# A row of Wh1 through DRAM in place of a transpose on TensorE, with new orders for slots, ramp and drain

## The chip, the core and the metric

The kernel runs on one core of one Trainium2 chip. A core has five engines with a queue each: TensorE (PE, matmuls), VectorE (DVE), ScalarE (ACT), GpSimd (POOL) and SyncE (SP, which here issues every DMA). They run side by side and wait for each other through semaphores. Matmuls write to PSUM (8 banks); the other operands lie in SBUF. GpSimd does not touch PSUM. The metric is device time in microseconds for one execution, as the median of several; lower is better.

## The reference

Two layers over 128 graphs of 128 nodes with 512 features. LN is the layer norm without weights.

```python
# layer 0: attention with 8 heads of 64; the mask multiplies the scores
h      = relu(LN(x))
q,k,v  = h @ Wq.T + bq, h @ Wk.T + bk, h @ Wv.T + bv     # per head
scores = (q @ k.T) * 64**-0.5 * (adj + adj)
ctx    = softmax(scores, axis=-1) @ v
x      = x + ctx @ Wo.T + bo
# layer 1: graph attention
h   = relu(LN(x))
Wh  = h @ W
Wh1 = Wh @ a[:512];  Wh2 = Wh @ a[512:]
e   = leaky_relu(Wh1 + Wh2.T, 0.2)                # e[i, j] = Wh1[i] + Wh2[j]
att = softmax(where(adj > 0.5, e, -9e15), axis=1)
x   = x + elu(att @ Wh)
```

## The kernel before

One graph is one tile of 128 rows. To keep float32 precision with float16 matmuls, every operand is split into a high and a low float16 part, and a product is three matmuls per block: high by low, low by high, high by high (`split_product`, lines 699 to 706). The high part is made on ACT, the low part on DVE or POOL.

The stages of a graph u: norm and split of h (`norm_1`, `h1_low`), transpose of both parts by a DMA transpose (`turn_h1`); projections of q and k for a pair of graphs at once (`project_qk`, banks `ps_qk_a` and `ps_qk_b`), values (`values`, bank `ps_v`), scores (`scores`, two banks), mask, maximum and exponential (`scores_mask`, `scores_max`, `scores_exp`), division and split (`probs_over_sum`, `probs_high`, `probs_low`), transpose of the probabilities by DMA (`turn_probs`), `context` (bank `ps_d`), `o_product` (bank `ps_o`) and `residual`, second norm and split (`norm_2`, `h2_low`), DMA transpose (`turn_h2`), Wh (`wh_product`, bank `ps_wh`), two dot products of Wh with the halves of a on DVE (`times_a`), the edges and their softmax (`edges_relu`, `edges_bar`, `edges_leaky`, `edges_max`, `edges_exp`, `att_inverse`, `att_high`, `att_low`), `h_product` (again bank `ps_d`), ELU and the sum (`h_relu`, `h_exp`, `elu_and_x`, `result`), and the store of the result (`store_y`).

The edges need Wh1 along the row, while the dot product leaves it as a column, one number per partition. Before, `edges` (lines 814 to 824) turns the broadcast column into a 128x128 matrix with one transposing matmul against the identity, into a part of the bank of `values`; `edges_relu` (ACT) and `edges_leaky` (DVE) read it there, so `values` of the next graph waits for `edges_leaky`, and the next `times_a` waits for `edges`.

There is no planner at run time. Each engine has its own list of steps, in three parts: `ramp()`, `slot(t)` and `drain()`. `n.run` (lines 238 to 249) plays the ramp, the slots 3 to 7, a hardware loop whose body holds four slots, the rest of the slots up to t = 123, and the drain, which writes out the last four graphs' steps one by one. `slot(t)` works on several graphs at once: values of t + 1, projections for t, scores of t, context of t - 2, Wh of t - 3, edges of t - 4, `h_product` of t - 5. Order within an engine is the order of the list; a step that waits holds up all that stands behind it. SP's queue is one such list too: a wait there for one transfer's data delays the issue of all later transfers.

Buffers used in turn limit how far engines run ahead: `p_parts` and `pT` (split probabilities and their transpose) have one copy, `wh_hi` and `wh_lo` two, `wh1` one, `y` two.

## Time and profile before

| what | us |
|---|---|
| median of 3 runs (2034.13 to 2037.19) | 2036.38 |
| the profiled execution's own time | 2038.7 |
| its span, first to last instruction | 2036.9 |

The granted clock of PE over the span is 0.995 of full speed. Times inside a trace are counted from the span's start. A row of a timeline has the start in us, the duration in us, the engine, the line of the kernel, the operation, output and input, and how many it merges; in brackets, how long the engine had been idle and what ended that wait. A list by line has the busy time and the mean of one. A duration of a matmul includes its way through the array, beside which the next one already runs, so busy times of single lines overlap.

### The profile page before, as it was taken

Reading aid. Unit: us, or ns where it says so; the run is one execution under the profiler, and the core shown is the slowest. Engines: PE = TensorE matmul, PEld = TensorE weight load, DVE = VectorE, ACT = ScalarE, POOL = GpSimd, SP = SyncE. Lnnn points to the kernel's source line nnn. Section 1 sums busy time; section 2 is a strip of 40 time slices with the busy share of each in tenths; the row PEclk is TensorE's granted clock in tenths of the full one; section 3 lists DMA queues with packets and bytes.
Section 4 is the critical chain, followed back from the end, with each engine's and each line's share of the span. In section 5 each row is a group of like instructions: output and inputs, shape, how many; then the busy total and the mean of one; then the engine's idle time right before and its main releaser. Section 6 shows DMA issues by size and latency. Waiting matters only on the chain.

```text
span 2036.9 us, 54408 instructions
## 1 busy us (share of the span) xinstructions
PE 1992.2 (98%) x17423; PEld 1273.5 (63%) x17423; DVE 1757.8 (86%) x4152; ACT 1595.5 (78%) x4491; POOL 1404.1 (69%) x1416
## 2 busy tenths in 40 slices
PE   5999999999999999999999999999999999999996
PEld 4666666666666666666666666666666666666652
DVE  8888888888888888888888888888888888888885
ACT  5777887787787788878778878887877887787774
POOL 3776776777677677677767767767776776777673
PEclk9999999999999999999999999999999999999998
DMA  7456555555555555555555555555555555554543
GB/s 215 107 125 125 127 136 122 128 131 122 131 124 132 126 124 132 124 131 127 125 129 123 134 125 124 131 122 132 126 127 127 122 136 123 127 131 121 123 96 78
DMA packets 611642, 258.30 MB, mean 127 GB/s; under 512 B 545040, under 2 KB 561424, under 8 KB 610960
## 3 DMA queue, kind: packets, MB, share of 16 engines
q1 hardware_dynamic: 611600, 257.78, 53.9%
q8 instruction: 22, 0.36, 0.1%
q14 instruction: 20, 0.16, 0.0%
HBM read 89.92 MB, written 33.55 MB: 61 GB/s over the span
## 4 chain that ended last, share of the span: by engine, by line
PE 96%; DVE 2%; DMA 1%; issue 0%; ACT 0%; POOLq 0%; SPq 0%; POOL 0%; ACTq 0%; DVEq 0%
PE ps_qk_b L702 6%; PE ps_qk_a L702 5%; PE ps_qk_b L705 5%; PE ps_qk_a L705 5%; PE ps_qk_b L703 5%; PE ps_qk_a L703 5%; PE ps_o L702 5%; PE ps_v_edge L702 5%; PE ps_v_edge L705 5%; PE ps_v_edge L703 5%; PE ps_o L703 5%; PE ps_whh L702 5%; PE ps_whh L703 5%; PE ps_whh L705 5%; PE ps_o L705 5%; PE ps_scores L744 5%
## 5 line engine op out<-in xcount | busy, mean ns | idle before, releaser
L557 POOL TENSOR_TENSOR p_parts<-probs,p_parts 128x512 f16<-128x512 f32 x256 | 340.0, 1329 | 410.8 <-ACT p_parts L1018 410.6
L993 ACT ACTIVATE probs<-probs,neg_max 128x128 f32<-128x128 f32 x1024 | 396.2, 407 | 0.6 <-DVE neg_max L1353 0.6
L513 POOL TENSOR_TENSOR qk_lo<-qk,qk_hi 128x512 f16<-128x512 f32 x256 | 301.9, 1179 | 14.1 <-DVE qk_hi L1303 14.1
L542 POOL TENSOR_TENSOR probs<-probs,row_inv_scaled 128x512 f32<-128x512 f32 x256 | 262.0, 1044 | 0.8 <-DVE row_inv_scaled L1411 0.7
L1449 DVE SCALAR_TENSOR_TENSOR x<-ps_o,undo,x_res 128x512 f32<-128x512 f32 x128 | 96.1, 751 | 149.8 <-PE ps_o L705 146.6
L993 ACT ACTIVATION_READ_ACCUMULATOR probs<-probs,neg_max 128x1 f32 x1024 | 211.7, 207 | 0.0
L1293 DVE TENSOR_TENSOR h_parts<-h,h_parts 128x512 f16<-128x512 f32 x256 | 208.1, 813 | 3.0 <-ACT h_parts L1047 2.9
L951 ACT ACTIVATE edge_relu<-ps_v_edge,wh 128x128 f32<-128x128 f32 x128 | 47.0, 367 | 198.8 <-PE ps_v_edge L823 194.9
L702 PE MATMUL ps_o<-woT_lo,ctxT_hi 128*128 128x512 f16 x512 | 194.9, 381 | 5.5 <-DVE ctxT_lo L1295 5.5
L702 PE MATMUL ps_whh<-w1T_lo,h2T 128*128 128x512 f16 x512 | 195.0, 381 | 4.9 <-DMA h2T<-h_parts 4.9
L703 PE MATMUL ps_whh<-w1T_hi,h2T 128*128 128x512 f16 x512 | 195.1, 381 | 0.0
L703 PE MATMUL ps_o<-woT_hi,ctxT_lo 128*128 128x512 f16 x512 | 195.1, 381 | 0.0
L702 PE MATMUL ps_v_edge<-wvT_lo,h1T 128*128 128x512 f16 x512 | 194.1, 379 | 0.0
L703 PE MATMUL ps_v_edge<-wvT_hi,h1T 128*128 128x512 f16 x512 | 194.0, 379 | 0.0
L1333 DVE CUSTOM_DVE_ANT_0 scrap<-ps_whh,a_row,undo 128x512 f32<-128x512 f32 x256 | 188.7, 737 | 5.5 <-ACT wh_hi L1009 5.2
L1345 DVE SCALAR_TENSOR_TENSOR probs<-ps_scores,undo,adj_sb 128x512 f32<-128x512 f32 x256 | 179.6, 743 | 3.5 <-PE ps_scores L744 1.8
L573 POOL TENSOR_TENSOR y<-elu_x,relu_h 128x512 f32<-128x512 f32 x128 | 163.1, 1274 | 23.4 <-DVE elu_x L1464 7.5
L1018 ACT ACTIVATE p_parts<-probs 128x512 f16<-128x512 f32 x256 | 163.4, 638 | 0.2 <-POOL probs L542 0.2
L527 POOL TENSOR_TENSOR x_res<-x_res,bo_all 128x512 f32<-128x512 f32 x128 | 163.3, 1276 | 0.0
L1001 ACT ACTIVATE v_hi<-ps_v_edge 128x512 f16<-128x512 f32 x128 | 76.4, 597 | 107.9 <-PE ps_v_edge L705 107.9
L1353 DVE TENSOR_REDUCE neg_max<-probs 128x8 f32<-128x1024 f32 x128 | 156.1, 1220 | 4.2
L987 ACT ACTIVATE ctxT_hi<-ps_ctx_hout 128x512 f16<-128x512 f32 x128 | 76.4, 597 | 78.0 <-PE ps_ctx_hout L705 77.9
(129 smaller groups left out, 6204.3 us busy)
## 6 DMA issues: line engine op xcount, KB each, us to landing
x_norm<-in_x SPq DMA_DIRECT2D x128, 256.0 KB, 2.9
x_res<-in_x SPq DMA_DIRECT2D x128, 256.0 KB, 2.9
out<-y SPq DMA_DIRECT2D x128, 256.0 KB, 2.1
adj_sb<-in_adj SPq DMA_DIRECT2D x128, 128.0 KB, 2.1
h1T<-h_parts SPq DMA_TRANSPOSE x128, 3.3
pT<-p_parts SPq DMA_TRANSPOSE x128, 4.5
h2T<-h_parts SPq DMA_TRANSPOSE x128, 3.5
w_raw<-in_WkT SPq DMA_DIRECT2D x1, 1024.0 KB, 6.8
```

The lines of the kernel that those rows point to most:

```text
L513: nc.gpsimd.tensor_tensor(qk_lo[at], qk[:, f0:f0 + 2], qk_hi[at], ALU.subtract).then_inc(done, 1)
L527: nc.gpsimd.tensor_tensor(x_res[:, u % TURNS], x_res[:, u % TURNS], bo_all[:], ALU.add)\
L542: nc.gpsimd.tensor_tensor(probs[:, u % 2, heads], probs[:, u % 2, heads], row_inv_scaled[:, u % 2, heads].unsqueeze(2) .to_broadcast([P, H ...
L557: nc.gpsimd.tensor_tensor(p_parts[:, 1, heads], probs[:, u % 2, heads], p_parts[:, 0, heads], ALU.subtract).then_inc(p_lo_made, 1)
L702: pe.matmul(dst, a_hi(c), b_lo(c), start=(c == 0), stop=False)
L703: pe.matmul(dst, a_lo(c), b_hi(c), start=False, stop=False)
L705: mm = pe.matmul(dst, a_hi(c), b_hi(c), start=False, stop=(c == blocks - 1))
L993: ins = nc.scalar.activation(probs[:, u % 2, h], probs[:, u % 2, h], ACT.Exp, bias=neg_max[:, u % 2, h:h + 1], accum_out=row_sum[:, u % 2, ...
L1018: nc.scalar.activation(p_parts[:, 0, heads], probs[:, u % 2, heads], ACT.Copy)\
L1293: nc.vector.tensor_tensor(dst, src, hi, ALU.subtract).then_inc(done, 1)
L1333: nc.vector.tensor_tensor_reduce(out=scrap[:], in0=ps_wh[:], in1=a_row[:, half], scale=(undo[:, 3:4], undo[:, 6:7])[half], scalar=0.0, op0 ...
L1345: ins = nc.vector.scalar_tensor_tensor(out=probs[:, u % 2, j * 4:(j + 1) * 4], in0=ps_s[:, j * E:(j + 1) * E].rearrange("p (h s) -> p h s" ...
```

## The change

Wh1's row no longer comes from PE. `store_wh1` writes the column of 128 numbers to DRAM, and `load_wh1_row` reads it back as a row, the same for all 128 partitions, into `wh1_row` in SBUF; both are issued by SP, the load one slot after the store. `edges` is gone from PE, with its waits, and `edges_relu` and `edges_leaky` read `wh1_row`. `wh1` and the row have two copies. The buffers of Wh's parts go from two to four and those of the probabilities from one to two; the new ones lie in the place of the raw weights, which are used in the ramp alone. All five engines have new orders for ramp, slot and drain; `values` of t (before: t + 1) now opens PE's slot, and `o_product` and `wh_product` stand ahead of `h_product`. In the ramp `wo_bv` moves from behind a projection for graph 2 to ahead of the second projection.

```diff
-        wh1 = sb("wh1", [P, 1])
+        wh1 = sb("wh1", [P, 2])
+
+        wh1_row = sb("wh1_row", [P, 2, S])
...
+        def wh_hi_of(u):
+            if u % TURNS < 2:
+                return wh_hi[:, u % 2]
+            return place_of_weights(1)[:, (4 + u % 2) * E:(5 + u % 2) * E]
+
...
+        def place_of_weights(j):
+            return w_raw[:, j].rearrange("p c e -> p (c e)").bitcast(F16)
+
...
+            def store_wh1(u):
+
+                if has(u):
+                    sp.wait_ge(wh1_made, n(u + 1))
+                    sp.dma_start(wh1_rows[u % 2].rearrange("(p b) -> p b", b=1), wh1[:, u % 2:u % 2 + 1])\
+                      .then_inc(wh1_out[u % 2], 16)
+
+            def load_wh1_row(u):
+                if has(u):
+                    sp.wait_ge(wh1_out[u % 2], n(16 * (u // 2 + 1), 32))
+                    sp.dma_start(wh1_row[:, u % 2], wh1_rows[u % 2].rearrange("(a p) -> a p", a=1).to_broadcast([P, S]))\
+                      .then_inc(wh1_row_in[u % 2], 16)
...
             def slot(t):
-                for k in (1, 2, 7, -6):
+                for k in (1, 2, 7, -5):
                     n(t + k)
-                store_y(t - 6)
-                h2_split(t - 3)
-                load_x_res(t + 1)
-                turn_h2(t - 3)
                 h1_split(t + 4)
                 load_adj(t + 2)
                 turn_h1(t + 4)
+                load_wh1_row(t - 4)
                 probs_split(t - 1)
                 load_x_norm(t + 7)
                 turn_probs(t - 1)
+                store_wh1(t - 3)
+                h2_split(t - 2)
+                load_x_res(t + 1)
+                turn_h2(t - 2)
+                store_y(t - 5)
...
+                h2T_used(B - 5)
                 turn_h2(B - 3)
+                x_res_used(B - 5)
+                load_x_res(B - 1)
                 probs_split(B - 1)
                 turn_probs(B - 1)
+                store_y(B - 6)
+                load_wh1_row(B - 4)
+                store_wh1(B - 3)
+                h2_split(B - 2)
+                h2T_used(B - 4)
+                turn_h2(B - 2)
+                store_wh1(B - 2)
+                h2_split(B - 1)
+                h2T_used(B - 3)
+                turn_h2(B - 1)
+                load_wh1_row(B - 3)
                 store_y(B - 5)
-                h2_split(B - 2)
-                turn_h2(B - 2)
-                h2_split(B - 1)
-                turn_h2(B - 1)
+                store_wh1(B - 1)
+                load_wh1_row(B - 2)
                 store_y(B - 4)
+                load_wh1_row(B - 1)
                 store_y(B - 3)
                 store_y(B - 2)
...
             def slot(t):
+                probs_over_sum(t - 1, 1)
                 probs_low(t - 1, 0)
-                edges_bar(t - 4)
-                x_and_bias(t - 1)
                 probs_low(t - 1, 1)
                 qk_low_a(t)
+                x_and_bias(t - 1)
+                rstd_2(t - 2)
                 rstd_1(t + 5)
-                rstd_2(t - 2)
+                qk_low_b(t)
+                edges_bar(t - 4)
+                probs_over_sum(t, 0)
                 result(t - 5)
-                qk_low_b(t)
-                probs_over_sum(t, 0)
-                probs_over_sum(t, 1)
...
-            def edges(u, values_of):
-
-                if has(u):
-                    pe.wait_ge(wh1_made, n(u + 1))
-                    if has(values_of):
-                        pe.wait_ge(v_lo_made, n(values_of + 1))
-                    elif u >= 1:
-                        pe.wait_ge(leaky_made, n(u))
-
-                    pe.matmul(edge_ps, wh1[:, 0:1].to_broadcast([P, P]), ident[:], is_transpose=True,
-                              start=True, stop=True).then_inc(edge_psum, 1)
+                                  lambda c: wh_hi_of(u), lambda c: wh_lo_of(u), 1).then_inc(hout_psum, 1)
...
@@ -830,91 +883,84 @@
                 project_qk(-2, 2, qk_b_psum, qk_b_made)
                 project_qk(-2, 0, qk_a_psum, qk_a_made)
                 turn_largest(2)
+                wo_bv()
                 pair_turned(-1)
                 project_qk(-1, 2, qk_b_psum, qk_b_made)
                 project_qk(-1, 0, qk_a_psum, qk_a_made)
+                turn_largest(3)
                 pair_turned(0)
                 project_qk(0, 2, qk_b_psum, qk_b_made)
...
                 project_qk(0, 0, qk_a_psum, qk_a_made)
-                turn_largest(3)
-                scores(0)
-                values(0, edges_of=-1)
+                scores(1)
+                values(0)
                 pair_turned(1)
                 project_qk(1, 2, qk_b_psum, qk_b_made)
-                values(1, edges_of=-1)
-                scores(1)
+                values(1)
+                project_qk(1, 0, qk_a_psum, qk_a_made)
...
             def slot(t):
-                values(t + 1, edges_of=t - 5)
+                values(t)
+                o_product(t - 3)
+                wh_product(t - 4)
+                h_product(t - 6, context_of=t - 3)
                 pair_turned(t)
                 project_qk(t, 0, qk_a_psum, qk_a_made)
+                project_qk(t, 2, qk_b_psum, qk_b_made)
                 context(t - 2, h_of=t - 6)
                 scores(t)
-                project_qk(t, 2, qk_b_psum, qk_b_made)
-                edges(t - 4, values_of=t + 1)
-                h_product(t - 5, context_of=t - 2)
-                o_product(t - 2)
-                wh_product(t - 3)
...
-                wh_product(B - 5)
                 context(B - 3, h_of=B - 7)
                 o_product(B - 3)
-                edges(B - 5, values_of=-1)
                 h_product(B - 6, context_of=B - 3)
                 wh_product(B - 4)
                 context(B - 2, h_of=B - 6)
                 o_product(B - 2)
                 h_product(B - 5, context_of=B - 2)
-                edges(B - 4, values_of=-1)
                 wh_product(B - 3)
                 context(B - 1, h_of=B - 5)
-                edges(B - 3, values_of=-1)
                 o_product(B - 1)
+                wh_product(B - 2)
                 h_product(B - 4, context_of=B - 1)
-                wh_product(B - 2)
+                wh_product(B - 1)
                 h_product(B - 3, context_of=-1)
-                edges(B - 2, values_of=-1)
-                wh_product(B - 1)
-                edges(B - 1, values_of=-1)
                 h_product(B - 2, context_of=-1)
                 h_product(B - 1, context_of=-1)
...
             def edges_relu(u):
                 if has(u):
-                    act.wait_ge(edge_psum, n(u + 1))
+                    act.wait_ge(wh1_row_in[u % 2], n(16 * (u // 2 + 1), 32))
                     act.wait_ge(wh2_made, n(u + 1))
                     if u >= 1:
                         act.wait_ge(leaky_made, n(u))
-                    nc.scalar.activation(edge_relu[:], edge_ps, ACT.Relu, bias=wh2[:, u % 2:u % 2 + 1],
+                    nc.scalar.activation(edge_relu[:], wh1_row[:, u % 2], ACT.Relu, bias=wh2[:, u % 2:u % 2 + 1],
                                          scale=1.0 - ALPHA).then_inc(edge_relu_made, 1)
...
@@ -1004,18 +1050,20 @@
             def wh_high(u):
                 if has(u):
                     act.wait_ge(wh_psum, n(u + 1))
-                    if u >= 2:
-                        act.wait_ge(hout_psum, n(u - 1))
-                    nc.scalar.activation(wh_hi[:, u % 2], ps_wh[:], ACT.Copy, scale=2.0 ** -PROD_BITS)\
+                    if u >= TURNS:
+                        act.wait_ge(hout_psum, n(u - TURNS + 1))
+                    nc.scalar.activation(wh_hi_of(u), ps_wh[:], ACT.Copy, scale=2.0 ** -PROD_BITS)\
...
             def slot(t):
-                norm_1_high(t + 4)
+                edges_exp(t - 5)
+                probs_high(t - 1, 0)
+                evacuate_qk(t, 2, qk_b_psum, qk_b_lo_made, qk_b_made)
+                evacuate_qk(t, 0, qk_a_psum, qk_a_lo_made, qk_a_made)
+                values_high(t + 1)
                 att_high(t - 5)
-                context_high(t - 2)
-                evacuate_qk(t, 0, qk_a_psum, qk_a_lo_made, qk_a_made)
-                probs_high(t - 1, 0)
+                probs_high(t - 1, 1)
+                scores_exp(t)
+                wh_high(t - 3)
+                h_relu(t - 5)
+                h_exp(t - 5)
                 edges_relu(t - 4)
-                evacuate_qk(t, 2, qk_b_psum, qk_b_lo_made, qk_b_made)
-                h_relu(t - 5)
-                probs_high(t - 1, 1)
-                h_exp(t - 5)
-                scores_exp(t)
-                edges_exp(t - 4)
-                wh_high(t - 3)
+                norm_2(t - 2)
                 norm_1(t + 5)
-                values_high(t + 2)
-                norm_2(t - 2)
                 norm_2_high(t - 2)
+                norm_1_high(t + 5)
+                context_high(t - 1)
...
@@ -1325,11 +1375,13 @@
                         if u == 0:
                             dve.wait_ge(a_in, 32)
                         if u >= 1:
-                            dve.wait_ge(edge_psum, n(u))
                             dve.wait_ge(wh2_made, n(u))
+                        if u >= 2:
+
+                            dve.wait_ge(leaky_made, n(u - 1))
                     else:
                         dve.wait_ge(wh1_made, n(u + 1))
-                    dst, done = (wh2[:, u % 2:u % 2 + 1], wh2_made) if half else (wh1[:, 0:1], wh1_made)
+                    dst, done = (wh2[:, u % 2:u % 2 + 1], wh2_made) if half else (wh1[:, u % 2:u % 2 + 1], wh1_made)
                     nc.vector.tensor_tensor_reduce(out=scrap[:], in0=ps_wh[:], in1=a_row[:, half],
                                                    scale=(undo[:, 3:4], undo[:, 6:7])[half],
                                                    scalar=0.0, op0=ALU.mult, op1=ALU.add, accum_out=dst).then_inc(done, 1)
@@ -1375,7 +1427,7 @@
                     dve.wait_ge(edge_barred, n(u + 1))
-                    nc.vector.scalar_tensor_tensor(out=leaky[:], in0=edge_ps, scalar=ALPHA, in1=edge_relu[:],
+                    nc.vector.scalar_tensor_tensor(out=leaky[:], in0=wh1_row[:, u % 2], scalar=ALPHA, in1=edge_relu[:],
                                                    op0=ALU.mult, op1=ALU.add).then_inc(leaky_made, 1)
...
                 scale_of(0)
                 shifted(1, 0, rstd1, shift1, h1_made)
+                magnitude(1)
+                h1_low(1)
+                undo_factors(0)
+                low_parts(0, 0)
                 norm_1_stats(2)
-                undo_factors(0)
+                low_parts(0, 1)
                 norm_1_stats_done(2)
                 variance(2, 0, aggr1, var1)
-                h1_low(1)
-                magnitude(1)
+                scale_of(1)
+                norm_1_stats(3)
                 shifted(2, 0, rstd1, shift1, h1_made)
-                low_parts(0, 0)
-                norm_1_stats(3)
-                low_parts(0, 1)
-                scale_of(1)
+                undo_factors(1)
                 norm_1_stats_done(3)
...
             def slot(t):
-                row_inverse(t - 1)
-                shifted(t - 3, 1, rstd2, shift2, h2_made)
-                times_a(t - 4, 0)
+                wh_low(t - 4)
+                h2_low(t - 3)
+                h1_low(t + 4)
+                context_low(t - 2)
+                scores_mask(t)
+                att_inverse(t - 5)
+                scores_max(t)
+                high_part(t, 0, qk_a_made, qk_a_hi_made)
+                residual(t - 2)
+                att_low(t - 5)
+                norm_2_stats(t - 2)
+                norm_2_stats_done(t - 2)
                 norm_1_stats(t + 5)
                 norm_1_stats_done(t + 5)
-                values_low(t + 1)
-                wh_low(t - 4)
-                h2_low(t - 3)
-                times_a(t - 4, 1)
-                context_low(t - 2)
-                att_low(t - 5)
-                high_part(t, 0, qk_a_made, qk_a_hi_made)
-                h1_low(t + 4)
-                scores_mask(t)
-                scores_max(t)
-                edges_leaky(t - 4)
-                edges_max(t - 4)
-                residual(t - 2)
-                variance(t + 5, 0, aggr1, var1)
-                norm_2_stats(t - 2)
-                norm_2_stats_done(t - 2)
-                barred_pairs(t)
                 high_part(t, 2, qk_b_made, qk_b_hi_made)
                 variance(t - 2, 1, aggr2, var2)
+                variance(t + 5, 0, aggr1, var1)
+                times_a(t - 3, 0)
+                values_low(t + 1)
+                shifted(t - 2, 1, rstd2, shift2, h2_made)
+                times_a(t - 3, 1)
+                shifted(t + 5, 0, rstd1, shift1, h1_made)
                 elu_and_x(t - 5)
-                shifted(t + 5, 0, rstd1, shift1, h1_made)
-                att_inverse(t - 4)
+                row_inverse(t)
+                edges_leaky(t - 4)
+                barred_pairs(t)
+                edges_max(t - 4)
```

## Rows read from the trace of the kernel before

**Rows 1.** The page, busy us, share of the span and instructions of each engine.

```profile
PE 1992.2 (98%) x17423; PEld 1273.5 (63%) x17423; DVE 1757.8 (86%) x4152; ACT 1595.5 (78%) x4491; POOL 1404.1 (69%) x1416
```

**Rows 2.** Table by stage: window, its us, busy us of each engine, clock, DMA.

```profile
1000.00:1463.40 463.40, 463.40 (x4082) 297.52 (x4081) 404.20 (x961) 370.31 (x1051) 326.97 (x331) 1.00 0.54 127
```

**Rows 3.** List of PE's waits: us in total, times, longest; the first of eleven.

```profile
PE ps_whh L686 <- DVE largest L1261: 11.0, 1, 11.0
```

**Rows 4.** List by line of PE: busy us, mean ns, idle before.

```profile
L823 PE MATMUL ps_v_edge<-ident,wh 128*128 128x128 f32 x128 | 35.1, 274 | 2.7 <-DVE wh L1333 1.8 <-DVE v_lo L1295 0.9
```

**Rows 5.** Timeline of PE in the loop: edges, h_product, first matmuls of Wh and values.

```profile
1006.28 0.27 PE L823 MATMUL ps_v_edge<-ident,wh 128*128 128x128 f32 x1
1006.39 0.38 PE L702 MATMUL ps_ctx_hout<-wh_lo,att_hi 128*128 128x512 f16 x1
...
1009.63 0.38 PE L702 MATMUL ps_whh<-w1T_lo,h2T 128*128 128x512 f16 x1
...
1012.22 0.38 PE L702 MATMUL ps_v_edge<-wvT_lo,h1T 128*128 128x512 f16 x1
...
1027.66 0.38 PE L702 MATMUL ps_v_edge<-wvT_lo,h1T 128*128 128x512 f16 x1
```

**Rows 6.** DMA issues: KB each, median us from issue to landing.

```profile
adj_sb<-in_adj SPq DMA_DIRECT2D x128, 128.0 KB, 2.1
...
bo_row<-in_bo SPq DMA_DIRECT2D x1, 256.0 KB, 7.7
b_col<-in_bias_columns SPq DMA_DIRECT2D x1, 6.0 KB, 2.3
```

**Rows 7.** Timeline of DVE: four rows of the loop, one of the ramp.

```profile
1020.32 0.68 DVE L1293 TENSOR_TENSOR h_parts<-h,h_parts 128x512 f16<-128x512 f32 x1
...
1032.56 1.00 DVE L1293 TENSOR_TENSOR h_parts<-h,h_parts 128x512 f16<-128x512 f32 x1
...
1035.42 0.43 DVE L1303 CAST qk_hi<-qk 128x512 f16<-128x512 f32 x1
...
1040.78 0.75 DVE L1449 SCALAR_TENSOR_TENSOR x<-ps_o,undo,x_res 128x512 f32<-128x512 f32 x1 [1.23 <-PE ps_o L705]
...
55.19 1.31 DVE L1303 CAST qk_hi<-qk 128x512 f16<-128x512 f32 x1
```

**Rows 8.** The ramp: timelines of DVE, PE, POOL; L695 from the chain of waits.

```profile
19.95 0.69 DVE L1359 BATCH_NORM_STATS2 stats<-x_norm 128x6 f32<-128x512 f32 x1
...
21.96 0.37 PE L702 MATMUL ps_qk_b<-h1T,wkT_hi 128*128 128x256 f16 x1 [2.71 <-DVE wkT_lo L1277]
...
30.33 0.27 PE L702 MATMUL ps_qk_b<-h1T,wqT_hi 128*128 128x256 f16 x1 [0.55 <-DVE wqT_lo L1277]
...
58.62 3.44 PE ps_o L695 x8
...
66.18 0.39 PE L702 MATMUL ps_v_edge<-wvT_lo,h1T 128*128 128x512 f16 x1
...
28.95 2.73 POOL L513 TENSOR_TENSOR qk_lo<-qk,qk_hi 128x512 f16<-128x512 f32 x1 [4.95 <-DVE qk_hi L1303]
...
32.86 1.16 POOL L513 TENSOR_TENSOR qk_lo<-qk,qk_hi 128x512 f16<-128x512 f32 x1 [1.17 <-DVE qk_hi L1303]
```

**Rows 9.** Timeline of PE in the drain: values(B-3), last scores, last Wh, last h_product.

```profile
1939.01 0.38 PE L702 MATMUL ps_v_edge<-wvT_lo,h1T 128*128 128x512 f16 x1
...
1974.50 0.23 PE L744 MATMUL ps_scores<-qk_lo,qk_hi 64*128 64x128 f16 x2
...
2018.43 0.61 PE L702 MATMUL ps_whh<-w1T_lo,h2T 128*128 128x512 f16 x1 [2.90 <-DMA h2T<-h_parts]
...
2029.38 0.61 PE L702 MATMUL ps_ctx_hout<-wh_lo,att_hi 128*128 128x512 f16 x1 [3.24 <-DVE att_lo L1295]
```

**Rows 10.** Timeline of the last graph: Wh1's accumulator is read, edges_relu starts.

```profile
2025.02 0.08 DVE L1333 DVE_READ_ACCUMULATOR2_ANT wh<- 128x1 f32 x1
2025.99 0.37 ACT L951 ACTIVATE edge_relu<-ps_v_edge,wh 128x128 f32<-128x128 f32 x1 [1.67 <-DVE wh L1333]
```

More of the change, by code:

```diff
@@ L186, in preln_gnn_two_layers @@
         p_lo_made = sem("p_lo_made")
-        p_turned = sem("p_turned")
+        p_turned = [sem(f"p_turned{j}") for j in range(2)]
         ctx_psum = sem("ctx_psum")
@@ L587, in ramp @@
                 qk_low_a(0)
-                rstd_1(6)
                 probs_over_sum(0, 0)
@@ L1633, in drain @@
+                h2_low(B - 5)
+                context_low(B - 4)
+                wh_low(B - 6)
+                times_a(B - 6, 1)
+                edges_leaky(B - 7)
                 edges_max(B - 7)
-                row_inverse(B - 3)
-                shifted(B - 5, 1, rstd2, shift2, h2_made)
-                elu_and_x(B - 8)
+                residual(B - 4)
+                row_inverse(B - 1)
                 att_inverse(B - 7)
-                scores_mask(B - 2)
-                scores_max(B - 2)
@@ L1653, in drain @@
+                shifted(B - 4, 1, rstd2, shift2, h2_made)
+                elu_and_x(B - 7)
+                times_a(B - 5, 1)
+                wh_low(B - 5)
+                h2_low(B - 4)
+                context_low(B - 3)
+                edges_leaky(B - 6)
                 edges_max(B - 6)
-                elu_and_x(B - 7)
-                scores_mask(B - 1)
-                shifted(B - 4, 1, rstd2, shift2, h2_made)
                 att_inverse(B - 6)
-                scores_max(B - 1)
-                context_low(B - 3)
```

593 lines of the change are left out of this document (305 added, 288 removed).

## The prediction

> **What bounds the kernel now.** I read the busy shares first: TensorE (PE) is busy 98% of the span, VectorE (DVE) 86% [rows 1]. A busy share does not say that an engine is the bound, so next comes the table by stage. In 463.4 us from the middle of the loop PE is busy for all 463.40, DVE for 404.20, ScalarE (ACT) for 370.31 and GpSimd (POOL) for 326.97 [rows 2]. A slot (one graph through every stage) starts again after 15.44 us, as the two starts of `values` show [rows 5], so the window holds 30 slots; DVE then works 404.20 / 30 = 13.47 us of each, and has 1.97 us left. The list of PE's waits ends it: the longest is one of 11.0 us for the first weights, and none of the eleven groups lies in the loop [rows 3]. So three stretches have different limits: a ramp that waits for weights, a loop of back-to-back matmuls, and a drain in which each graph's chain leaves PE idle. In the loop only two things count: work taken off PE, or a new wait that PE would feel.
>
> **The loop: what the change takes off PE.** `edges` is one transposing matmul per graph. The list by line gives it 35.1 us in all, 274 ns each [rows 4]. That is the trap of this profile: matmuls are pipelined and a duration includes a tail that runs beside the next one. What PE loses is the distance from its start to the next start: 1006.28 to 1006.39, 0.11 us [rows 5]. Between the ramp and the drain's first matmul there are 120 of them (graphs 0 to 119). The sum: 120 x 0.11 = **-13.2 us**. The changes of tile shape on PE (projection, context, scores, and back to full rows) number three in a slot before and after.
>
> **The loop: what it adds.** A store of 128 elements and a load of 128 rows of 512 bytes, both on SP's queue. No row has such transfers. The nearest are the 6 KB bias columns, 2.3 us, and the 128 KB `adj`, 2.1; the far end is the broadcast `bo`, 7.7, which landed behind a weight matrix [rows 6]. I take 2.3 and 2.1. To see what these and the new order hide behind, I set one slot of 15.44 - 0.11 = 15.33 us out: PE's products one after the other from 0, then each engine's new queue with the durations of its rows, every step at the later of its queue's turn and its wait.
> - The store waits for `times_a(t-3, 0)`, at about 24.9. Queued behind it on SP are the loads of `x_res` and the transpose of `h2`; that transpose waits for `h2_low(t-2)` until 29.9 anyway, so the store's wait delays nothing.
> - The row is loaded in the next slot, some 8.3 us after the store was issued: even 7.7 us would be over. Queued behind this wait is `turn_probs`, on which `context` depends; its own wait (`probs_low`) ends 2 us later.
> - The row is used by `edges_relu` on ACT about 6.8 us after its load is issued. With 2.1 nothing waits. With 7.7 ACT stalls 0.9 us, which it has: `context_high`, last in its slot, waits 1.7 us for PE.
> - The tightest place that I find is `h_product`: on DVE `att_low` stands behind `residual`, which waits for the end of `o_product`. The residual takes 0.75 [rows 7], `att_low` about a third of a us; between `o_product` and `h_product` PE runs one `wh_product`, 2.59 us from start to start [rows 5]. That leaves 1.3 us.
>
> So I cost the additions in the loop at nothing, as long as DVE's spare time lasts: 1.97 - 0.11 = 1.86 us per slot. `edges_relu` and `edges_leaky` now read the row from SBUF in place of PSUM, with the same shapes.
>
> Here a rule speaks against the change. The rows: the same 128x512 subtraction on DVE took 0.68 us at 1020.32 and 1.00 at 1032.56, where POOL was running [rows 7]. The Trainium skill, GPSIMD Engine Reference, section Specifications, says that GpSimd shares its SBUF interfaces with VectorE, and that instructions with two SBUF inputs contend; by that rule `edges_leaky`, which had one input in PSUM, becomes one that POOL can hold up. The trace agrees that such stretching exists.
>
> **The ramp.** PE's first projection starts at 21.96 behind the low parts of Wk on DVE [rows 8]. The new queue takes a `stats` (0.69 at 19.95, 0.60 to the next start), a variance and a shift from in front of them: about 1.05 us sooner. Then PE waited 0.55 us for the low parts of Wq [rows 8]; `wo_bv`, 3.44 us of work that stood at 58.62, now lies in that place and covers it. Against this `scores(0)` moves ahead of the projection that used to cover POOL's `qk_low`: I find it waiting 0.5 us. Sum: -1.05 - 0.55 + 0.5 = **-1.1 us**, checked at the state where `values(3)` begins (66.18 before [rows 8], 65.05 by hand after). The unknown is POOL's step, 1.16 alone at 32.86 but 2.73 at 28.95 beside DVE [rows 8]: 1.57 worse gives +0.5; if it hides, -1.6.
>
> **The drain.** The same state is reached where `values(B-3)` starts, 1939.01 [rows 9]; count from there. Before, the last scores start 35.5 us later (1974.50), the last `wh_product` 79.4 (2018.43), the last `h_product` 90.4 (2029.38) [rows 9]. By hand, with the new queues: last scores at 29.2, since three products of older graphs now stand behind them; but that lead is spent. `context`, `h_product` and `elu_and_x` take turns in one PSUM bank, so contexts come 9 to 10 us apart whatever waits ahead of them, and the last `wh_product` starts at 80.0: +0.6. From there the chain is longer: before, wh1 was ready with the read of the accumulator that starts at 2025.02 and ends at 2025.10, and `edges_relu` began at 2025.99, 0.89 later [rows 10]; now store and load stand between, 2.3 + 2.1 = 4.4. That is +3.5, and **+4.1 us** with the 0.6. With both transfers at 2.1 it is +3.9; a hand-made walk over some 90 us is not good to better than 3 us, so I use +1 to +8; with both at 7.7 it would be +15.1.
>
> The Trainium skill, DMA: Bandwidth & Descriptors, section Anatomy of one DMA, gives about 2.0 us of fixed cost per transfer, most of it the receipt from the memory written; that would be 4.0 us in place of 4.4. The trace's 2.3 us for 6 KB is near it.
>
> **Sum.** The profiled execution took 2038.7 us with a span of 2036.9: 2038.7 - 13.2 - 1.1 + 4.1 = 2028.5. The median shown, 2036.4, lies 2.3 below the profiled one, so I forecast **2026.2**, with -1.6 to +0.5 of the ramp and +1 to +8 of the drain: 2022 to 2032.
>
> **Rivals.**
> - The drain fills its gaps. The last scores start 6.3 us sooner; if the bank does not hold the contexts back, about 5 us of that reach the end, in place of the loss of 4.1: 2026.2 - 9.1 = 2017. For it: PE's drain is full of waits. Against: three products share that bank. 0.13.
> - The drain eats the gain. Where the row's landing is nearer to `bo`'s, or the store of one graph holds SP's queue in front of another's transposes, the drain costs 12 in place of 4.1: 2034 (2032 to 2040). For it: SP is one queue in order, and in the drain every graph meets both transfers. Against: adj's 2.1. 0.12.
> - Slower: DVE becomes the loop's bound. Place: DVE's queue, from `residual` round to the next one; it decides from 1.86 us of stretch per slot. A cast took 0.43 at 1035.42 but 1.31 at 55.19 [rows 7], 0.88 more; two casts, and 0.32 for the other subtraction, make 2.08. Then the slot is 15.33 + 0.22 = 15.55, 0.11 more than now: +13.2 in place of -13.2, or 2053. Each further 0.1 us costs 12. Against: by hand both casts fall where POOL waits. 0.10.
> - `edges` was worth its whole duration, 35.1 us: 2026.2 - 21.9 = 2004. Against: the start of the next matmul [rows 5]. 0.03.
>
> **How the numbers follow.** This kernel's measurement can tell about 0.2%, 4.1 us, from no change, so faster means under 2032.3 and slower over 2040.5. My forecast has 0.62. Faster: 0.62 + 0.13 + 0.03 = 0.78; same: 0.12; slower: 0.10. The range 2014 to 2038 leaves out the slower rival, the whole duration, and the outer quarter of each of the two drain rivals, 0.19; the far transfers (2037) lie in it.
>
> **What would show it.** Right: PE busy in the whole of a loop window, a slot of 15.33 us, DVE's idle time near 1.9 per slot, `values(3)` near 65, and about 3.5 us more between wh1 and `edges_relu` of the last graph. Wrong: any wait of PE in the loop (for `att_lo` or `ctxT_lo`: DVE or ACT too late; for `pT` or `h2T`: SP's queue), a first wait of `edges_relu` for the row, or a last `wh_product` far from 80 us after `values(B-3)`.

## The result: 9% slower, and the profile after

The changed kernel takes 2220.86 us (median; 2208.41 to 2226.36), the kernel before 2035.26 in the same comparison: ratio 1.0899, 95% interval 1.088 to 1.0918. The forecast was 2026.2, its range ended at 2038. The profiled execution took 2216.11, with a span of 2214.0, so 177.1 more than before.

The page's busy shares, the answer to [rows 1]:

```profile
PE 2016.3 (91%) x17295; PEld 1250.3 (56%) x17295; DVE 1927.8 (87%) x4152; ACT 1634.8 (74%) x4491; POOL 1446.0 (65%) x1416
```

PE has 128 instructions fewer, as intended, but no longer fills the span. The table by stage, the window of [rows 2]:

```profile
1000.00:1463.40 463.40, 430.38 (x3727) 267.14 (x3728) 412.30 (x879) 349.09 (x972) 311.30 (x303) 1.00 0.59 121
```

PE is now idle for 33.0 of 463.4 us in the middle of the loop, where before it was idle for none. The list of PE's waits names what it waits for (us in total, times, longest), where [rows 3] had nothing of the loop:

```profile
PE ps_whh L770 <- DMA h2T<-h_parts: 129.0, 117, 5.2
PE ps_ctx_hout L770 <- DVE att_lo L1345: 22.6, 7, 8.4
```

117 waits, nearly one in each slot, are for the transpose of `h2`, which `wh_product` reads. The list of DMA issues (KB each, median us from issue to landing), the answer to [rows 6]:

```profile
x_norm<-in_x SPq DMA_DIRECT2D x128, 256.0 KB, 3.3
x_res<-in_x SPq DMA_DIRECT2D x128, 256.0 KB, 5.2
out<-y SPq DMA_DIRECT2D x128, 256.0 KB, 4.9
adj_sb<-in_adj SPq DMA_DIRECT2D x128, 128.0 KB, 4.2
wh_row<-wh_rows SPq DMA_DIRECT2D x128, 64.0 KB, 3.6
h1T<-h_parts SPq DMA_TRANSPOSE x128, 4.8
h2T<-h_parts SPq DMA_TRANSPOSE x128, 5.8
```

In the same list of the kernel before, `x_res` landed after 2.9, `out` and `adj_sb` after 2.1, `h1T` after 3.3, `h2T` after 3.5. So it is not the new transfers that PE waits for. Old ones became slow, and most of all those that SP issues next behind the store of wh1 (`x_res`, `h2T`, `out`, `adj_sb`). The timeline of SP (the issuing instructions) shows that order in one slot, and, below the gap, the drain, where little else is under way:

```profile
995.76 0.33 SPq L395 DMA_DIRECT2D wh_rows<-wh  x1
1001.27 0.34 SPq L388 DMA_DIRECT2D x_res<-in_x  x1
1001.66 1.23 SPq L368 DMA_TRANSPOSE h2T<-h_parts  x1
...
2189.51 0.32 SPq L395 DMA_DIRECT2D wh_rows<-wh  x1
2189.87 0.43 SPq L401 DMA_DIRECT2D wh_row<-wh_rows  x1
2191.51 0.34 SPq L408 DMA_DIRECT2D out<-y  x1
2197.06 0.32 SPq L401 DMA_DIRECT2D wh_row<-wh_rows  x1
```

The last row load waits for the store of 2189.51 and goes out at 2197.06: the store of 512 bytes took about 7.5 us to land, where I had put 2.3. In the slot above, `x_res` and `h2T` are issued 5.5 and 5.9 us after a store, so within that time.

### The profile page after: what moved, and what is told of

Its sections match the earlier page's. It is cut to its first block, busy times and chain, and to the rows that moved or that the text cites. A ratio compares the mean times of both kernels' runs of the same rounds, so it can differ in the third digit from the quotient of the medians.

```text
span 2214.0 us, 54158 instructions
## 1 busy us (share of the span) xinstructions
PE 2016.3 (91%) x17295; PEld 1250.3 (56%) x17295; DVE 1927.8 (87%) x4152; ACT 1634.8 (74%) x4491; POOL 1446.0 (65%) x1416
## 4 chain that ended last, share of the span: by engine, by line
DVE 35%; DMA 24%; PE 23%; issue 10%; ACT 2%; another core or an unknown queue 2%; SPq 2%; DVEq 0%; POOL 0%; POOLq 0%; ACTq 0%
DMA h2T<-h_parts 23%; DVE h_parts L1343 6%; PE ps_whh L770 4%; DVE scrap L1385 4%; DVE barred L1454 4%; PE ps_whh L773 4%; PE ps_whh L771 4%; DVE elu_x L1516 3%; DVE qk_hi L1353 2%; DVE probs L1397 2%; DVE shift L1367 2%; SPq L388 1%; DVE w_raw L1345 1%; DVE stats L1411 1%
## 5 line engine op out<-in xcount | busy, mean ns | idle before, releaser
L610 POOL TENSOR_TENSOR probs<-probs,row_inv_scaled 128x512 f32<-128x512 f32 x256 | 320.4, 1253 | 119.2 <-DVE row_inv_scaled L1463 119.0
L770 PE MATMUL ps_whh<-w1T_lo,h2T 128*128 128x512 f16 x512 | 200.1, 391 | 129.2 <-DMA h2T<-h_parts 129.0
L1343 DVE TENSOR_TENSOR h_parts<-h,h_parts 128x512 f16<-128x512 f32 x256 | 304.3, 1225 | 1.0 <-ACT h_parts L1095 1.0
L625 POOL TENSOR_TENSOR p_parts<-probs,p_parts 128x512 f16<-128x512 f32 x128 | 164.1, 1282 | 196.7 <-ACT p_parts L1066 185.1
L625 POOL TENSOR_TENSOR w_raw<-probs,w_raw 128x512 f16<-128x512 f32 x128 | 163.0, 1274 | 196.8 <-ACT w_raw L1066 188.1
L770 PE MATMUL ps_v<-wvT_lo,h1T 128*128 128x512 f16 x512 | 195.4, 382 | 2.8 <-issue 1.8
L771 PE MATMUL ps_v<-wvT_hi,h1T 128*128 128x512 f16 x512 | 194.1, 379 | 0.0
L1039 ACT ACTIVATION_READ_ACCUMULATOR probs<-probs,neg_max 128x1 f32 x1024 | 192.0, 187 | 0.0
L770 PEld LDWEIGHTS ps_whh<-w1T_lo,h2T 128*128 128x128 f16 x512 | 50.5, 99 | 236.9 <-DMA h2T<-h_parts 146.8
L633 POOL TENSOR_TENSOR rstd<-var_eps,minus_half 128x1 f32<-128x1 f32 x128 | 70.1, 548 | 125.7 <-DVE var_eps L1359 125.7
```

Source lines behind the costliest of these rows:

```text
L610: nc.gpsimd.tensor_tensor(probs[:, u % 2, heads], probs[:, u % 2, heads], row_inv_scaled[:, u % 2, heads].unsqueeze(2) .to_broadcast([P, H ...
L625: nc.gpsimd.tensor_tensor(p_parts_of(u)[:, 1, heads], probs[:, u % 2, heads], p_parts_of(u)[:, 0, heads], ALU.subtract).then_inc(p_lo_made, 1)
L770: pe.matmul(dst, a_hi(c), b_lo(c), start=(c == 0), stop=False)
L771: pe.matmul(dst, a_lo(c), b_hi(c), start=False, stop=False)
L1039: ins = nc.scalar.activation(probs[:, u % 2, h], probs[:, u % 2, h], ACT.Exp, bias=neg_max[:, u % 2, h:h + 1], accum_out=row_sum[:, u % 2, ...
L1343: nc.vector.tensor_tensor(dst, src, hi, ALU.subtract).then_inc(done, 1)
```

## The experiments

**First: is it the order on SP, the store, the load, or the new order of the engines?** Three theories: QUEUE (an `x_res` load that the store has slowed holds up `h2T` in SP's queue), CROWD (SP issues too much at once) and DVE (VectorE's queue has become too long). In `e1_h2_first`, `h2T` goes ahead of most of `x_res` (16 of its 128 rows still stand in front):

```diff
                 h2_split(t - 2)
-                load_x_res(t + 1)
+                load_x_res(t + 1, [(0, 16)])
                 turn_h2(t - 2)
+                load_x_res(t + 1, [(16, P)])
```

> The changed kernel with one thing moved: in SP's slot the transpose of h2 is issued ahead of the x_res load instead of behind it. [...] The changed kernel's trace: h2T lands 5.8 us after its issue (3.5 before the change), TensorE waits 129.0 us in all in 117 waits for it, and the x_res packets ahead of it in the same queue take up to 1.7 us each right behind the store of wh1. Theory QUEUE (the transpose is held in its queue by an x_res load that the store of wh1 has slowed): h2T lands after about 3.5 us again, the 129 us of waits fall below 20, time 2216 - 110 to 2216 - 130, so 2085 to 2105. Theory CROWD (any transfer issued then is slow, as seven of a slot's nine DMAs are issued within about 7 us): h2T still takes over 5 us, time 2190 to 2220. Theory DVE (VectorE's queue, with casts and h2_low stretched beside GpSimd, has become longer than the slot): h2T lands early but h2_low is as late, the waits move to other products, time 2150 to 2220.

Measured: 2273.65 us, ratio 1.1146 (1.1092 to 1.12), slower still. The waits of PE:

```profile
PE ps_whh L772 <- DMA h2T<-h_parts: 105.1, 80, 6.4
PE ps_ctx_hout L772 <- DVE att_lo L1347: 32.1, 13, 9.6
PE ps_ctx_hout L772 <- DMA w_raw<-w_raw: 20.3, 5, 7.1
PE ps_qk_a L772 <- DMA h1T<-h_parts: 17.5, 21, 2.2
PE ps_ctx_hout L772 <- DMA pT<-p_parts: 12.5, 3, 6.7
```

Waits for `h2T` fell by a fifth, and waits for the other transposes (`h1T`; `pT`, half of which is named `w_raw` here) came up in their place. The place of `x_res` was not the cause; QUEUE in this form falls.

`e2_no_transfers` takes both transfers out of the loop (the bodies of `store_wh1` and `load_wh1_row` are empty, and `edges_relu` reads a row loaded once); `e3_no_store` takes out the store alone:

```diff
-                    sp.wait_ge(wh1_out[u % 2], n(16 * (u // 2 + 1), 32))
-                    sp.dma_start(wh1_row[:, u % 2], wh1_rows[u % 2]...
+                    sp.wait_ge(wh1_made, n(u + 1))
+                    sp.dma_start(wh1_row[:, u % 2], x[0, u % 2, 0:S]...
```

> The changed kernel without the two transfers of wh1 in the loop: the row is loaded once in the ramp from the input x and every batch's edges use that, so the attention's values are not the reference's; nothing stores wh1. All else, the new order with it, stays. QUEUE: without the store x_res lands after about 3 us and h2T after 3.5 to 4, time 2030 to 2100. CROWD: two of nine DMAs of a slot fewer, the rest still close together: h2T about 5 us, time 2150 to 2200. DVE: the time stays at 2150 to 2220.

> The changed kernel without the store of wh1 (128 packets of 4 bytes); the row load stays, in its place and waiting for the same step of VectorE, but reads a row of the input x, so the attention's values are not the reference's. QUEUE: it is the store that slows x_res, so this comes out as the kernel without both transfers does, within 15 us, 2030 to 2110. CROWD: nearer to the changed kernel, 2170 to 2210. DVE: 2150 to 2220. A second form of QUEUE, in which the row load is what slows the transfers: 2190 to 2220 here, and fast only without both.

These two runs, and later those that read the row from `x`, leave out Wh1 itself: their attention has other values than the reference's, and only their times are used.

Measured: 2046.41 us without both (ratio 1.0046, 1.0031 to 1.0061), 2043.17 without the store (1.0029, 1.0018 to 1.0039). Without the store the load costs nothing; the store costs all of 2220.86 - 2043.17 = 178 us. CROWD and DVE fall as explanations of the 9%. `e4_before_plus` asks the reverse: the kernel before, its edges on PE, with both transfers added and used by nobody:

```diff
                 store_y(t - 6)
+                store_wh1(t - 4)
                 h2_split(t - 3)
                 load_x_res(t + 1)
                 turn_h2(t - 3)
...
                 turn_h1(t + 4)
+                load_wh1_row(t - 5)
```

> The kernel before, in its own order, with the two transfers of wh1 added in the loop and used by nobody: the store stands just ahead of the x_res load on SP, as in the changed kernel, the row load of the batch ahead of it behind the transpose of h1. The edges stay on TensorE. QUEUE: x_res slows by some 2 us and h2T lands that much later, but in the order of before TensorE takes h2T about 3 us after it has landed (issued at 1003.2, landed 3.5 us later, used from 1009.6 to 1010 on in the slots around 1000 us), so 2035 to 2060. CROWD: the order of before spreads the issues, 2035 to 2045. DVE: 2035 to 2045, VectorE gets no new work. A fourth reading, that the transfers themselves stall the whole core whatever the order: over 2120.

Measured: 2364.33 us, ratio 1.1588 (1.1545 to 1.163), nearly twice the harm. Its DMA issues:

```profile
x_res<-in_x SPq DMA_DIRECT2D x128, 256.0 KB, 8.1
out<-y SPq DMA_DIRECT2D x128, 256.0 KB, 2.1
adj_sb<-in_adj SPq DMA_DIRECT2D x128, 128.0 KB, 5.7
...
h2T<-h_parts SPq DMA_TRANSPOSE x128, 8.8
```

`h2T` lands 5.3 us later. Before, it was issued at 1003.2, landed 3.5 later and was read from 1009.63 [rows 5]: a margin of 2.9. So 120 x (5.3 - 2.9) = 288 us should be lost, and 327 were. In the changed kernel `h2T` lands 5.8 - 3.4 = 2.4 us later than without the store, and 178 / 120 = 1.5 us a slot are lost: a margin of 0.9. The trace without the store shows about the same: `h2T` is issued at 999.78, lands 3.4 later and is read from 1003.94, a margin of 0.8.

**Second: what is dear in the store?** `e5_spread` sets its words 512 bytes apart, `e6_sbuf` keeps the row in SBUF, `e7_two_stores` makes the store twice, `e8_act_store` issues it from ACT's queue:

```diff
 e5
-        wh1_rows = nc.dram_tensor("wh1_rows", [2, P], F32).ap()
+        wh1_rows = nc.dram_tensor("wh1_rows", [2, P, S], F32).ap()
...
-                    sp.dma_start(wh1_rows[u % 2].rearrange("(p b) -> p b", b=1), wh1[:, u % 2:u % 2 + 1])
+                    sp.dma_start(wh1_rows[u % 2][:, 0:1], wh1[:, u % 2:u % 2 + 1], ...)
 e6
+        wh1_line = sb("wh1_line", [1, 2, S])
...
+                    sp.dma_start(wh1_line[0:1, u % 2], wh1[:, u % 2:u % 2 + 1])
...
+                    sp.dma_start(wh1_row[:, u % 2], wh1_line[0:1, u % 2].unsqueeze(1).to_broadcast([1, P, S]))
 e7
+                    sp.dma_start(wh1_copy[u % 2].rearrange("(p b) -> p b", b=1), wh1[:, u % 2:u % 2 + 1])
 e8, in ACT's slot
                 norm_2_high(t - 2)
+                store_wh1(t - 3)
                 norm_1_high(t + 5)
```

> The changed kernel with the words of the store 512 bytes apart in DRAM instead of side by side: still 128 packets of 4 bytes, each to a place of its own. The row load, as in the run without the store, reads a row of the input x (a load of the spread words would be 128 times 128 packets), so the attention's values are not the reference's. To be set against 2043.17 without the store and against the changed kernel's 2220.86. Theory LINE (the writes hinder each other because all 128 go into the same 512 bytes): 2040 to 2080. Theory SMALL (a 4-byte write to DRAM is dear wherever it goes): 2180 to 2240.

> The changed kernel with the row kept in SBUF instead of DRAM: the store writes the same 128 words of 4 bytes into one row of one partition, the load copies that row to all 128 partitions. Same queue, same places, same waits; nothing is left out. LINE and SMALL (it is DRAM that is slow with the writes) both expect 2040 to 2080, with h2T landing after 3.5 to 4 us. A third theory, PACKETS (128 tiny packets, wherever they go, hold up the DMA engines): 2190 to 2230. A load that reads one partition 128 times might be slow by itself; then its landing is longer than the 3.6 us of the load from DRAM, which edges have 6.8 us for.

> The changed kernel with the store made twice, the second directly behind the first, into another 512 bytes of DRAM; the row load waits for both. The step from no store to one is 2220.86 - 2043.17 = 178 us, 1.5 us a slot, of which h2T's margin has already swallowed some. If each store holds up what follows by a time of its own (LINE, SMALL), the second adds at least as much as the first: h2T lands 2.4 us later still or more, all of it on the path, 2216 + 120 x 2.4 = 2500 or above. If the harm comes once however many stores there are (a switch from reading to writing): 2220 to 2260.

> The changed kernel with the loop's store issued from ScalarE's queue, behind norm_2_high, instead of SP's; all else on SP in the same order. If the harm is that transfers stand behind the store in SP's own queue: x_res and h2T land after about 3 and 3.5 us again, 2040 to 2090. If the store occupies what all queues share (the DMA engines, or DRAM): h2T still takes over 5 us, 2180 to 2300.

Measured: `e5_spread` 2044.37 us (ratio 1.0037, 1.0026 to 1.0049), `e6_sbuf` 2046.41 (1.0053, 1.0036 to 1.007), `e7_two_stores` 2454.08 (1.2046, 1.2026 to 1.2066), `e8_act_store` 2658.57 (1.3074, 1.3051 to 1.3097). So 128 packets of 4 bytes are harmless in SBUF, and in DRAM too when each has a place of its own: PACKETS and SMALL fall, LINE stands. Each packed store has its own price: the second added 233 us. That is less than the 280 I asked for, and `h2T` lands after 7.2 us there, 1.4 more than with one. And it is not SP's queue that holds the others: from ACT's queue the store does more than three times the harm. The DMA issues of `e8_act_store`:

```profile
x_res<-in_x SPq DMA_DIRECT2D x128, 256.0 KB, 7.9
out<-y SPq DMA_DIRECT2D x128, 256.0 KB, 7.5
adj_sb<-in_adj SPq DMA_DIRECT2D x128, 128.0 KB, 7.0
...
h1T<-h_parts SPq DMA_TRANSPOSE x128, 7.6
h2T<-h_parts SPq DMA_TRANSPOSE x128, 8.5
```

Nearly everything on SP's queue is slow there, though the store has left it. The store occupies something that both queues share; whether that is the DMA engines or the DRAM, no run shows.

Why it does more harm from ACT was not tried, but two things in the trace go with it:

```profile
1001.54 0.39 PE L769 MATMUL ps_whh<-w1T_lo,h2T 128*128 128x512 f16 x1 [3.14 <-DMA h2T<-h_parts]
...
1002.03 0.63 PE L769 MATMUL ps_whh<-w1T_lo,h2T 128*128 128x512 f16 x1
1002.45 0.63 PE L770 MATMUL ps_whh<-w1T_hi,h2T 128*128 128x512 f16 x1
...
1009.12 0.33 ACTq L993 DMA_DIRECT2D wh_rows<-wh  x1
...
1013.34 1.23 SPq L368 DMA_TRANSPOSE h2T<-h_parts  x1
```

First, `h2T` is issued 4.2 us behind the store, where it was 5.9 in the changed kernel, and lands after 8.5 us instead of 5.8; in `e4_before_plus`, where it follows after 4.35 us, it lands after 8.8. Second, PE's clock falls behind the longer waits: after 3.14 us of idle time the matmuls of `wh_product` start 0.43 us apart, the lower of PE's two levels (1.2 GHz), where they start 0.22 apart at full clock. Over the span the granted clock is 0.919, against 0.986 in the changed kernel. Of the 430 us between the two spans PE is idle for 259 and busy, with the same products, for 171. No run separated the two.

**Third: closing the gaps.** The spread runs also read the row from elsewhere. `e9_store_only` keeps the packed store and reads elsewhere; `e10_64_bytes` sets the words 64 bytes apart; `e11_sbuf_drain` exchanges two transfers in the drain of `e6_sbuf`:

```diff
 e9
-                    sp.dma_start(wh1_row[:, u % 2], wh1_rows[u % 2]...
+                    sp.dma_start(wh1_row[:, u % 2], x[0, u % 2, 0:S]...
 e10, with the row load of e9
-        wh1_rows = nc.dram_tensor("wh1_rows", [2, P], F32).ap()
+        wh1_rows = nc.dram_tensor("wh1_rows", [2, P, 16], F32).ap()
 e11, in SP's drain
+                load_wh1_row(B - 2)
                 store_wh1(B - 1)
-                load_wh1_row(B - 2)
```

> The changed kernel with its store as it is (128 words side by side in DRAM) while the row load reads a row of the input x, so the attention's values are not the reference's. The runs with the spread store and without a store both also read elsewhere, so a load of a row just written is not yet excluded as the cause. LINE: the store alone does the harm, 2190 to 2230, h2T landing after 5.5 to 6 us. READ BACK (128 reads of a row whose writes are still under way): 2040 to 2080.

> The changed kernel with the words of the store 64 bytes apart instead of 4 (packed, 2220.86) or 512 (2044.37); the row load reads a row of the input x, as in those runs, so the attention's values are not the reference's. 8 words now share 512 bytes and none shares 64. If what the writes hinder each other in is 64 bytes or less: 2040 to 2055, store landed after 1.4 us. If it is 512 bytes and the harm goes by the words in it: 8 of 128, a sixteenth of 178 us, also near 2055. If it is a larger piece of DRAM: 2150 to 2220. So this bounds the piece from above only.

> The kernel with the row kept in SBUF (2046.41) with one exchange in SP's drain: the row load of the batch before the last is issued ahead of the last batch's store of wh1, not behind it. In the trace of the SBUF kernel that load waits on SP until 2019.49 us because the store ahead of it waits for the last product, though its own data were stored at 2009.50; behind its landing ScalarE holds edges_relu and behind that the exponential of the batch ahead. The load would go out near 2013, and the batch before the last has its edges some 6 us sooner, but the last batch's own chain (store 2018.98, load, landing near 2026) then decides: time 2042 to 2045, a gain of 2 to 4 us. If the tail is bound elsewhere: 2046. Neither beats the kernel before (2036.38).

Measured: `e9_store_only` 2364.44 us (ratio 1.1635, 1.1608 to 1.1662), `e10_64_bytes` 2043.20 (1.0041, 1.0025 to 1.0056), `e11_sbuf_drain` 2046.69 (1.0056, 1.0043 to 1.007). In the last, the exchanged load goes out at 2012.86, where it was 2019.49 in `e6_sbuf`, yet the span is only 1.3 us shorter and the median no better: the tail is bound elsewhere, as told below. READ BACK falls: the packed store does its harm with the row load reading elsewhere. With that same row load, 60 bytes more between the words take away all 321 us of it. The DMA issues of `e10_64_bytes`:

```profile
x_res<-in_x SPq DMA_DIRECT2D x128, 256.0 KB, 2.9
...
h2T<-h_parts SPq DMA_TRANSPOSE x128, 3.5
wh_rows<-wh SPq DMA_DIRECT2D x128, 0.5 KB, 1.4
```

Its DMA queue (packets, MB, share of 16 engines' span):

```profile
q1 hardware_dynamic: 648464, 266.25, 55.7%
```

and that of `e9_store_only`:

```profile
q1 hardware_dynamic: 648464, 266.25, 59.6%
```

The packets and the bytes are the same to the last one; only the addresses of 128 words differ. The spaced store lands after 1.4 us, the packed one after about 7.5: in the drain the last row load goes out 2.4 us behind the spaced store (2018.50 to 2020.88), and 7.5 behind the packed one of the changed kernel.

The Trainium skill, DMA: Bandwidth & Descriptors, section Specifications, says that transfers below 512 bytes are done as read-modify-writes. By that alone the spaced words should be as dear as the packed ones, and they are not: what counts here is how close the words lie. Sixteen in each 64 bytes are dear; one in 64, which is still eight in 512, is not. Where between the two the limit lies, and what in the memory it is, was not tried.

Two runs on what was left. `e12_before_64` is `e4_before_plus` with the spacing and row load of `e10_64_bytes`; `e13_store_alone` is the changed kernel with the packed store and no row load in the loop (as in `e2_no_transfers`; the next use of wh1's buffer waits for its store).

```diff
 e12
-        wh1_rows = nc.dram_tensor("wh1_rows", [2, P], F32).ap()
+        wh1_rows = nc.dram_tensor("wh1_rows", [2, P, 16], F32).ap()
 e13
-                    sp.dma_start(wh1_row[:, u % 2], wh1_rows[u % 2]...
...
+                            dve.wait_ge(wh1_out[u % 2], n(16 * (u // 2), 32))
```

> The kernel before with the two added transfers used by nobody, as in the run that gave 2364.33, but with the store's words 64 bytes apart, and the row load from the input x. If the packed words are the whole harm in this order too: 2034 to 2042, h2T landing after 3.5 to 3.7 us. If two more transfers a slot have a price of their own in the order of before: 2045 to 2070.

> The changed kernel with the packed store alone: the row is loaded once in the ramp from the input x and used by every batch, so the attention's values are not the reference's, and there is no row load in the loop. If reading the row back from where it was just written lowers the store's harm: about 2364, as with the load from x. If the load from x raises it: 2180 to 2225.

Measured: `e12_before_64` 2035.88 us (ratio 0.9998, 0.9988 to 1.0008): in the order of before two transfers more in a slot cost nothing, and the packed words were the whole of 327 us (the row load reads `x` here, and reading back had already fallen as a cause). `e13_store_alone` 2297.61 (1.1296, 1.1265 to 1.1327), between its two theories. Why the same packed store costs 178 us with the row read back, 2297.61 - 2046.41 = 251 with no load, and 2364.44 - 2043.17 = 321 with a load from elsewhere, stays open. In all three `h2T` is issued 5.9 us behind the store; it lands after 5.8, 6.4 and 6.8 us, and PE waits 129.0, 202.8 and 236.7 us for it. No run beats the kernel before.

## Why the prediction was wrong

**The step that failed** is "the store's wait delays nothing" and, from it, "I cost the additions in the loop at nothing". It asked when the store would start, when it would land, and who waits for it. Even the landing of 7.5 us lay inside its bounds (2.3 to 7.7), and ACT waited for the row three times in the whole run. The step never asked what the store does to the transfers issued behind it. `x_res` and `h2T`, named in the same sentence as queued behind it, kept their durations of before in the hand-made slot. The term's measured price is +178 us, in place of 0. The 2.0 us per transfer that the prediction cites from the Trainium skill (DMA: Bandwidth & Descriptors, section Anatomy of one DMA) are stated there for transfers issued by GpSimd; here, from SP, the packed store took about 7.5 us and the row load 3.6.

**The tightest place** was not `h_product`: `wh_product` has 0.8 us of margin for `h2T`, less than the 1.3 forecast for `h_product` (whose terms, 2.59 - 0.75 - 0.34, make 1.5), and "any wait of PE in the loop (for `pT` or `h2T`: SP's queue)" was indeed the sign of the error.

The other terms can be read from the run without the store, span 2042.9 against 2036.9. Its PE timeline: `values(3)`, `values` three slots apart in the loop, and the last three `h_product`s:

```profile
63.57 0.39 PE L768 MATMUL ps_v<-wvT_lo,h1T 128*128 128x512 f16 x1
...
998.60 0.39 PE L768 MATMUL ps_v<-wvT_lo,h1T 128*128 128x512 f16 x1
...
1044.84 0.39 PE L768 MATMUL ps_v<-wvT_lo,h1T 128*128 128x512 f16 x1
...
2024.00 0.61 PE L768 MATMUL ps_ctx_hout<-wh_lo,att_hi 128*128 128x512 f16 x1 [4.01 <-DVE att_lo L1343]
...
2030.78 0.61 PE L768 MATMUL ps_ctx_hout<-w_raw,att_hi 128*128 128x512 f16 x1 [5.32 <-DVE att_lo L1343]
...
2035.39 0.61 PE L768 MATMUL ps_ctx_hout<-w_raw,att_hi 128*128 128x512 f16 x1 [3.14 <-DVE att_lo L1343]
```

ACT's timeline of the same run, its casts of Wh for graph 120 and for the last graph (1939.67 and 2023.72 in the kernel before):

```profile
1931.54 0.57 ACT L1053 ACTIVATE wh_hi<-ps_whh 128x512 f16<-128x512 f32 x1
...
2020.03 0.60 ACT L1053 ACTIVATE w_raw<-ps_whh 128x512 f16<-128x512 f32 x1 [2.72 <-PE ps_whh L771]
```

- **Ramp, -1.1 forecast:** `values(3)` at 63.57 against 66.18 [rows 8], -2.6. Right in sign, undersized.
- **Edges, -13.2 forecast:** the slot is (1044.84 - 998.60) / 3 = 15.41 us, not 15.33. From `values(3)` to the cast of graph 120 it is 1931.54 - 63.57 = 1867.97 against 1939.67 - 66.18 = 1873.49 before: **-5.5**. PE no longer does `edges`, but some 0.07 of the 0.11 us per slot comes back between other products. Where was not tried. (At this mark the two orders differ by one `h_product`, 0.65 us, so the split between loop and drain is no better than that.)
- **Drain, +4.1 forecast:** cast of graph 120 to cast of the last graph 88.5 against 84.05, +4.4 for 0.6; last cast to the end 22.9 against 13.2, **+9.7** for 3.5. The sum is +14.1, the drain rival's place at about its size. Its mechanism, though, was not the row: without either transfer the last cast stands at 2020.07 and the end at 2042.93, the same 22.9. I had followed the last graph's chain alone. In the new order three `h_product`s still stand behind the last cast, 4.6 to 6.8 us apart, each waiting for `att_lo`; before there were two, at 2025.32 and 2029.38 [rows 9]. No run tried the drain of before in the new order.

-2.6 - 5.5 + 14.1 = +6.0, the difference of the spans. So even a harmless store leaves the change 0.3 to 0.5% slower: that is the drain, not the loop.

**VectorE** came nearer to its rival than I thought. The same window of the run without the store:

```profile
1000.00:1463.40 463.40, 463.40 (x4057) 292.21 (x4055) 455.84 (x963) 382.40 (x1053) 352.83 (x332) 1.00 0.56 132
```

and its list by line of DVE, 500 to 1900 us (busy us, mean ns, idle before):

```profile
L1341 DVE TENSOR_TENSOR h_parts<-h,h_parts 128x512 f16<-128x512 f32 x182 | 220.8, 1252 | 0.0
L1351 DVE CAST qk_hi<-qk 128x512 f16<-128x512 f32 x181 | 138.8, 767 | 3.1
...
L1452 DVE TENSOR_SCALAR barred<-adj_sb 128x128 f32<-128x128 f32 x91 | 98.4, 1081 | 0.0
...
L1343 DVE SCALAR_TENSOR_TENSOR att_lo<-att,att_stat,att_hi 128x128 f16<-128x128 f32 x91 | 51.1, 561 | 0.0
...
L1428 DVE SCALAR_TENSOR_TENSOR leaky<-wh_row,edge_relu 128x128 f32<-128x128 f32 x91 | 25.7, 283 | 0.0
```

DVE is busy for 455.84 of 463.40 us, 15.16 of each slot; against 13.47 before that is 1.69 of the 1.86 that I gave it. It is idle for 0.25 us of a slot, where 1.9 was the sign of being right; that PE did not feel it was close. The same lines of the kernel before had means of 819, 424, 233, 343 and 280 ns. `edges_leaky` (280 before, 283 here) is the step that the rule cited in the prediction from the Trainium skill (GPSIMD Engine Reference, section Specifications) made suspect. This run hardly tests it: at 1011.60 us `edges_leaky` runs in a gap of POOL's, which starts again at 1011.76. `att_lo`, which also has two inputs in SBUF, fits the rule: it had POOL idle beside it before, has POOL busy beside it here, and went from 343 to 561 ns. That POOL's work also stretched the subtractions, the casts and `barred` is likely from their new places beside it, but not shown; a cast took 1.08 us at 1006.87 and 0.42 at 1003.83, with POOL at work beside both.

## What to carry to other kernels

Price a new transfer twice: by who waits for it, and by every transfer behind it, each with its margin (here 1 to 3 us). A store of one word per partition into adjacent DRAM words is a case where the second price is everything. Keep the row in SBUF (`e6_sbuf` computes all of the reference), or give each word 64 bytes; of the latter only the store was measured, not reading the spaced words back. And when work leaves a chain, follow in the drain not the last item alone but all that are still under way.

## What the runs showed of the hardware

- 128 four-byte writes side by side in DRAM landed after about 7.5 us in a quiet stretch (8.5 in `e9_store_only`), the same writes 64 bytes apart after 1.4, and into one row of SBUF after 2.0. Loads, stores and transposes that SP issued some 4 to 8 us behind the packed ones landed 1.4 to 5.3 us later than without them, on whichever of the two queues tried the store was. The closer behind the store `h2T` went out, the later it landed: 5.8 to 6.8 us after its issue at a distance of 5.9 (three runs), 8.5 and 8.8 at 4.2 and 4.35.
- Issued from ACT's queue, the packed store cost 2658.57 - 2043.17 = 615 us, against 178 from SP's. The distance to `h2T` and PE's granted clock (0.919 against 0.986) both differ between the two; no run tried them one by one.
